# Local head's values kept 16 wide, and half of the norms moved to GpSimd, in a convolution, attention and expert kernel

**Trace summary.** One profiled execution on the slowest core, in us unless ns is written; L12 is line 12 of the kernel. 1 busy time (PEld: TensorE's weight loads), 2 busy tenths in 40 slices (PEclk: granted clock), 3 DMA queues, 4 the chain that ended last, 5 costly groups with the idle time before them and its releaser, 6 DMA issues.

```text
span 818.1 us, 19815 instructions
## 1 busy us (share of the span) xinstructions
PE 737.2 (90%) x5201; PEld 627.8 (77%) x5201; DVE 596.5 (73%) x1935; ACT 469.1 (57%) x1254; POOL 469.6 (57%) x525
## 2 busy tenths in 40 slices
PE   2999999378999999976999999999989999999992
PEld 1343333167999999866889898999989999999991
DVE  3698898766899998748677776646535656688885
ACT  4445542157777777545665556676665555666661
POOL 1111211036688999955377775777777764466662
PEclk9999999878999999989999999999999999999996
DMA  7221120120000000000211112433323322356664
GB/s 194 101 73 52 52 76 0 50 88 1 2 2 2 2 2 2 2 0 1 78 55 53 54 53 69 111 83 83 85 77 93 105 78 67 118 151 174 176 186 132
DMA packets 56087, 56.86 MB, mean 70 GB/s; under 512 B 10149, under 2 KB 47669, under 8 KB 55605
## 3 DMA queue, kind: packets, MB, share of 16 engines
q1 hardware_dynamic: 46416, 37.89, 16.6%
q0 software_dynamic: 8448, 17.45, 6.3%
q10 hardware_dynamic: 1124, 0.34, 0.2%
HBM read 32.95 MB, written 22.69 MB: 68 GB/s over the span
## 4 chain that ended last, share of the span: by engine, by line
PE 57%; DVE 12%; ACT 4%; issue 4%; DMA 1%; POOL 1%; DVEq 0%; SPq 0%; POOLq 0%; ACTq 0%
PE bank L1485 10%; PE bank L1457 5%; PE bank L1470 5%; PE bank L1459 5%; PE bank L1458 5%; PE bank L753 3%; PE bank L1795 2%; PE bank L787 2%; PE bank L1442 2%; PE bank L1751 2%; PE bank L816 2%; PE bank L818 2%; PE bank L817 2%; PE bank L794 2%; PE bank L759 1%
## 5 line engine op out<-in xcount | busy, mean ns | idle before, releaser
L1388 POOL DMA_INDIRECT mixed<-yt,sidx x136 | 131.3, 965 | 86.3 <-ACT yt L1543 52.7
L1485 PE MATMUL bank<-w2T,hmt 128*128 (+1 forms) x816 | 114.1, 276 | 0.0
L566 DVE TENSOR_TENSOR res<-bank,norm 128x512 f32<-128x512 f32 x144 | 91.5, 683 | 16.4 <-PE bank L369 13.3
L1485 PEld LDWEIGHTS bank<-w2T,hmt 128*128 128x128 f32 (+1 forms) x816 | 102.3, 192 | 0.1
L1562 DVE TENSOR_TENSOR hm<-bank,sl 128x342 f32<-128x342 f32 x136 | 69.8, 514 | 37.3 <-ACT sl L1510 33.6
L1556 DVE TENSOR_TENSOR xl<-bank,xh 128x128 fp32r<-128x128 f32 x136 | 39.4, 290 | 65.9 <-ACT xh L1505 63.3
L463 POOL TENSOR_TENSOR redu<-redu_full,redu 32x512 fp32r<-32x512 f32 x16 | 20.5, 1284 | 110.8 <-ACT redu L435 110.8
L1239 POOL DMA_INDIRECT xs<-hx,didx x64 | 62.1, 970 | 24.8 <-issue 18.6
L1510 ACT ACTIVATE sl<-bank 128x342 f32<-128x342 f32 x136 | 62.1, 457 | 16.7 <-PE bank L1459 6.1
L369 PEld LDWEIGHTS bank<-redu,w_taps 128*128 128x128 f32 x144 | 26.3, 194 | 57.9 <-DVE res L566 35.9
L369 PE MATMUL bank<-redu,w_taps 128*128 128x512 f32 x144 | 66.3, 508 | 4.4 <-DVE res L566 3.4
(11 more groups left out here) (283 smaller groups left out, 2079.1 us busy)
## 6 DMA issues: line engine op xcount, KB each, us to landing
xg<-xs SPq DMA_DIRECT2D x136, 65.0 KB
res<-mixed SPq DMA_DIRECT2D x14, 512.0 KB, 4.1
xcm<-in_x_by_channel SPq DMA_DIRECT2D x8, 512.0 KB, 5.0
tok<-in_x SPq DMA_DIRECT2D x8, 512.0 KB, 4.2
out<-tok SPq DMA_DIRECT2D x14, 256.0 KB
mixed<-yt,sidx POOLq DMA_INDIRECT x136
w2T<-in_L_ffn_w SPq DMA_DIRECT2D x1, 1536.0 KB, 6.6
raw<-in_L_ffn_w SPq DMA_DIRECT2D x1, 1368.0 KB, 6.1
```

Source lines behind the costliest of these rows:

```text
L566: dve.tensor_tensor(prod[t].rearrange("p (h w) -> p h w", w=SIDE), tapb[g % TB][:, :].rearrange("p (h w) -> p h w", w=SIDE), norm[s][:, 16 ...
L1388: pool.indirect_dma_start(mixed, bass.IndirectOffsetOnAxis(sidx[n % RY][:, :], 0), yt[n % RY][:, :], None).then_inc(scattered[n % RS], 16)
L1485: ins = pe.matmul(y_bank(n)[:, 0:P], hmt[n % 2][0:m, k, :], w2T[0:m, c], start=(k == 0), stop=(k == len(HT) - 1))
```

**Starting point.**

| what | us |
|---|---|
| median time | 816.09 |
| the profiled execution's own time | 819.88 |
| its span | 818.1 |
| busy in the span: PE / DVE / ACT / POOL | 737.2 / 596.5 / 469.1 / 469.6 |
| 250 to 260 us: PE / DVE / ACT / POOL busy | 10.00 / 9.07 / 7.61 / 9.92 |
| 340 to 350 us: PE / DVE / ACT / POOL busy | 7.46 / 9.38 / 3.86 / 7.55 |
| key turn to key turn (L773), start of one step to the next | 242.84 to 263.51 |
| eight turns of the keys (L773) in the chain | 0.87 |
| GpSimd L1000 and L1018, the two bias adds, each | 2.36 and 2.37 |
| GpSimd L1007 for the last image, from 336.83 | 5.94 |
| VectorE L118 and L119 in the chain at 342.85 and 345.17 | 2.29 and 2.28 |

**Reference program.**

```python
# x: (8, 32, 32, 128); 8 images of 1024 tokens, 8 heads of 16, 1 of them local
x = x + conv(group_norm(x))                     # per-pixel weights, 3x3
t = tokens(x)
def attn(x):
    h = layer_norm(x) * g1 + b1
    q, kv = h @ Wq.T, h @ Wkv.T                 # keys and values are the same
    # head 0: softmax over a window of 32 and its two neighbours
    lout = softmax(q0 @ kv0.T * 16 ** -0.5, window) @ kv0
    # heads 1 to 7: linear attention
    gout = (softmax(q, channels) * 16 ** -0.5) @ (softmax(kv, tokens).T @ kv)
    x = x + concat(lout, gout) @ Wproj.T + bproj
    return x + gelu(layer_norm2(x) @ W1.T + b1) @ W2.T + b2
t = t + attn(ln(t))
t = t + experts(ln(t))                          # top 2 of 8, silu(h1) * h3
```

**Modification.** The values of the local head are no longer multiplied by Wproj. Their 16 rows are turned from the middle image's q and k rows (V0), the local product (O0) writes 16 rows for each of four column groups, and ScalarE copies these into the 16 rows of `qcm` that held the local keys; the result is then one product per tile. The projection bias goes into the mix. GpSimd norms the second half of each image, its normalising is one operation for two tiles, its bias add is gone, and the down bias of the last two images is added later.

```diff
-                     (1, "S2"), (1, "S3"), (1, "MIX"), (0, "VW0"), (0, "VW1"), (0, "VW2"), (0, "KT0"), (0, "KT1"), (2, "Y0"), (2, "Y1")]
+                     (1, "S2"), (1, "S3"), (2, "O0"), (1, "V0"), (1, "MIX"), (0, "KT0"), (0, "KT1"), (2, "Y0"), (2, "Y1")]
...
+                    def turn_values(name):
+                        emptied(pe, "QST1", now)
+                        for j in range(BT + 1):
+                            ins = pe.transpose(bank(n, name)[:, j * HD:(j + 1) * HD], qcm[now % 2][0:HD, j * P:(j + 1) * P], ident[0:HD, 0:HD])
+                    def local(name):
+                        emptied(pe, "PT3", old)
+                        emptied(pe, "V0", old)
+                        for t in range(2):
+                            for m in range(BT // 2):
+                                o = bank(n, name)[m * WIN:m * WIN + HD, t * P:(t + 1) * P]
+                                pe.matmul(o, v0[old % 2][:, 2 * m + t, :], pta[:, 2 * m + t, :], start=True, stop=False, skip_group_check=True)
+                            for m in range(BT // 2):
+                                o = bank(n, name)[m * WIN:m * WIN + HD, t * P:(t + 1) * P]
+                                ins = pe.matmul(o, v0[old % 2][:, 2 * m + t + 1, :], ptb[:, 2 * m + t, :], start=False, stop=True,
+                                                skip_group_check=True)
...
-                            pe.matmul(o, qcm[old % 2][:, WIN + j * P:WIN + (j + 1) * P], mixs[old % 2][:, :], start=True, stop=False)
-                            pe.matmul(o, pta[:, j, :], vw[old % 3][:, j, :], start=False, stop=False)
-                            ins = pe.matmul(o, ptb[:, j, :], vw[old % 3][:, j + 1, :], start=False, stop=True)
+                            ins = pe.matmul(bank(n, name)[:, t * P:(t + 1) * P], qcm[old % 2][:, WIN + j * P:WIN + (j + 1) * P],
+                                            mixs[old % 2][:, :], start=True, stop=True)
...
+                    def local_out():
+                        done(act, "O0", old)
+                        done(act, "V0", old)
+                        for m in range(BT // 2):
+                            ins = act.activation(qcm[old % 2][0:HD, WIN + 2 * m * P:WIN + (2 * m + 2) * P],
+                                                 bank(n, "O0")[m * WIN:m * WIN + HD, 0:2 * P], ACT.Copy)
+                        read(2, ins)
...
                         q_exp(0)
                         q_exp(1)
+                    if old is not None:
+                        local_out()
                     if now is not None:
                         weights(2)
                         weights(3)
                     if new is not None:
                         q_exp(2)
                         q_exp(3)
-                        values_out(0)
-                        values_out(1)
-                        values_out(2)
+                    if now is not None:
+                        values_out()
+                    if new is not None:
                         keys_raised(0)
...
             def pool_program(pool, between):
+                def norm_second(i):
+                    if i >= 2:
+                        done(pool, "HT1", i - 2)
+                    for j in range(CT, BT):
+                        t = i * BT + j
+                        ins = pool.tensor_scalar(ht[i % 2][:, j, :], tok[:, t, :], sc_c[:, t:t + 1], sc_d[:, t:t + 1], ALU.mult, ALU.add)
+                    ins.then_inc(S["ht_ready1"], 1)
...
-                        pool.tensor_tensor(u[now % 2][:, :, :], u[now % 2][:, :, :],
-                                           bproj_row[:, :].rearrange("p (a c) -> p a c", a=1).to_broadcast([P, BT, P]),
-                                           ALU.add).then_inc(S["u_ready"], 1)
+                        ins.then_inc(S["u_ready"], 1)
...
-                        for j in (2 * m, 2 * m + 1):
-                            ins = pool.tensor_scalar(sm[now % 2][:, j, :], sm[now % 2][:, j, :], linv[:, j:j + 1], None, ALU.mult)
-                        ins.then_inc(S["s_ready"], 1)
+                        mine = sm[now % 2][:, 2 * m:2 * m + 2, :]
+                        pool.tensor_tensor(mine, mine, linv[:, 2 * m:2 * m + 2].rearrange("p (h a) -> p h a", a=1).to_broadcast([P, 2, SPAN]),
+                                           ALU.mult).then_inc(S["s_ready"], 1)
...
+                    if n + 2 < BATCH:
+                        norm_second(n + 2)
                     if now is not None:
                         residual()
-                    if old is not None:
+                    if old is not None and n < BATCH - 1:
                         add_down()
```

More of the change, by code:

```diff
@@ L166, in conv_attn_moe @@
         N1G, N1B, N2G, N2B, BRED, BUP = 0, 1, 2, 3, 4, 5
-        bproj_row = sb("bproj_row", [P, P])
+        bproj_head = sb("bproj_head", [P, P])
         bdown_row = sb("bdown_row", [P, P])
@@ L468, in step @@
                                 low_part((12, 15).index(g))
-                    pool.memset(norm[1][:, :, :], 0.0).then_inc(S["bordered"], 1)
+                    pool.memset(bproj_head[:, :], 0.0)
+                    pool.memset(norm[1][:, :, :], 0.0)
+                    pool.drain()
+                    pool.sem_inc(S["bordered"], 1)
                     pool.wait_ge(S["bordered"], 2)
@@ L665, in attention @@
         def attention(ph):
+            sm = [sb(f"sm{s}", [P, BT, SPAN], scope=ph) for s in range(2)]
+            pta = sb("pta", [P, BT, P], scope=ph)
+            ptb = sb("ptb", [P, BT, P], scope=ph)
             ht = [sb(f"ht{s}", [P, BT, P], scope=ph) for s in range(2)]
-            hcm = sb("hcm", [P, (BT + 1) * P], scope=ph)
+            hcm = sb("hcm", [P, PIX], scope=ph)
             u = [sb(f"u{s}", [P, BT, P], scope=ph) for s in range(2)]
             kvt = [sb(f"kvt{s}", [P, BT, P], scope=ph) for s in range(2)]
-            vw = [sb(f"vw{r}", [P, BT + 1, P], scope=ph) for r in range(3)]
+            v0 = [sb(f"v0{s}", [P, BT + 1, HD], scope=ph) for s in range(2)]
             qs = sb("qs", [P, BT, P], scope=ph)
-            qcm = [sb(f"qcm{s}", [P, PIX + 2 * WIN], scope=ph) for s in range(2)]
+            qcm = [sb(f"qcm{s}", [P, PIX + P], scope=ph) for s in range(2)]
             q0 = sb("q0", [P, PIX], scope=ph)
@@ L677, in attention @@
             ekt = sb("ekt", [P, BT, P], scope=ph)
-            sm = [sb(f"sm{s}", [P, BT, SPAN], scope=ph) for s in range(2)]
-            pta = sb("pta", [P, BT, P], scope=ph)
-            ptb = sb("ptb", [P, BT, P], scope=ph)
             ctxs = sb("ctxs", [P, P], scope=ph)
@@ L689, in attention @@
             kinv = sb("kinv", [P, 1], scope=ph)
+            linear_rows = sb("linear_rows", [P, 1], scope=ph)
+            local_rows = sb("local_rows", [P, 1], scope=ph)
             nmax = sb("nmax", [P, BT], scope=ph)
@@ L720, in bank @@
             def bank(n, name):
-                return banks[(n * len(ORDER) + [k for _, k in ORDER].index(name)) % 8]
+                return banks[(n * len(ORDER) + [k for _, k in ORDER].index(name) + 2) % 8]
             def done(eng, name, image):
@@ L743, in turn_h @@
                     def turn_h(name, c):
-                        w(pe, "ht_ready", 2 * new + c + 1)
+                        w(pe, f"ht_ready{c}", new + 1)
                         for j in range(CT):
@@ L755, in q_and_k @@
                         return ins
[L757 to L760, removed]
+                    def turn_values(name):
+                        emptied(pe, "QST1", now)
+                        for j in range(BT + 1):
+                            ins = pe.transpose(bank(n, name)[:, j * HD:(j + 1) * HD], qcm[now % 2][0:HD, j * P:(j + 1) * P], ident[0:HD, 0:HD])
+                        return ins
+                    def local(name):
[9 more added lines that the diff above has]
+                                                skip_group_check=True)
                         return ins
@@ L853, in step @@
                     job("S3", scores, 3)
+                    job("O0", local)
+                    job("V0", turn_values)
                     job("MIX", mix)
-                    job("VW0", values, 0)
-                    job("VW1", values, 1)
-                    job("VW2", values, 2)
                     job("KT0", turn_keys, 0)
@@ L878, in h_out @@
                         if new:
-                            done(act, "VW2", new - 1)
-                        read(0, act.activation(hcm[:, WIN + c * CHUNK:WIN + (c + 1) * CHUNK], bank(n, f"HT{c}")[:, :],
+                            done(act, "QK3", new - 1)
+                        read(0, act.activation(hcm[:, c * CHUNK:(c + 1) * CHUNK], bank(n, f"HT{c}")[:, :],
                                                ACT.Identity, bias=col[:, N1B:N1B + 1], scale=col[:, N1G:N1G + 1]))
@@ L893, in q_exp, with values_out @@
                         act.activation(qs[:, 2 * m:2 * m + 2, HD:P], qs[:, 2 * m:2 * m + 2, HD:P], ACT.Exp).then_inc(S["q_exp"], 1)
```

(40 more changed lines are left out.)

36 lines of the change are left out of this document (10 added, 26 removed).

**Predicted.** TensorE was taken to bound the attention at 20.67 us a step, then a ScalarE loop at 20.6 us. From 816.1 us, 1 (steps), 1.5 (first images) and 3 (last image) came off: about 811 us, range 803 to 822.

**Outcome.** The kernel now needs 1.1% more time.

The changed kernel takes 824.18 us (median of 4 runs, 822.87 to 824.73) against 815.58 us: a ratio of 1.0106, 95% interval 1.0075 to 1.0137. It is about 8.6 us slower, where I had forecast 811 us and a range that ends at 822. The profiled execution took 824.53 us, its span is 822.7 us. The profiled execution shown ahead of the prediction was 4 us over that kernel's median, so I compare with a second profile of the same kernel (815.58 us, span 813.8 us).

A forecast was written before the change was run, and what follows sets the result against it.

The forecast's parts named there:

- What bounds the attention, and how much TensorE is spared: Attention: TensorE is full at 20.67 us a step; the change cuts its own work to about 17.0 us.
- a loop through ScalarE then binds: Attention steps: key exponentials to scores 6.4 us, plus 7.0 and 7.2, make 20.6 us, saving about 1 us over six steps.
- One term: Attention, ScalarE: waiting for the local product and four copies of 0.27 us start the second scores' exponentials about 1.0 us later.
- The step that failed: Attention: TensorE comes about 3 us too early for the key exponentials and waits; six full steps still save 1 us or so.
- the two ends: About 1.5 us saved on VectorE's path into the first images, 3 us at the last image through GpSimd's adds.
- The strongest way to the other side: Attention: local products take 3.6 us without overlap, ScalarE's loop grows 2.7 us for six steps, 827 us; slower by over 0.3%: 0.20.

**Why the prediction was wrong.**

The main cause: in each step of the attention TensorE waits 2.97 us for ScalarE's key exponentials, ahead of the key turn (its transposes of those exponentials), and in some steps its clock falls to half speed behind that wait. Filling the wait with twelve products whose results are thrown away brought the changed kernel from 824.18 to 815.82 us (ratio to the kernel before 1.0106 and 0.9982), with every steady step (from the third key turn on) at 20.88 us. In the profiles the five whole steps there fell from 108.65 to 104.40 us by it, and the attention from its first to its eighth key turn by 5.0 us. Another 3.1 us of the gain lie in the expert stage, and that they come from the filling is not shown.

**What bounds the attention, and how much TensorE is spared: right.** I said that TensorE was full at 20.67 us a step and that its work would fall to about 17.0 us, as the sixteen narrow products lie over one another in four column groups. It fell to 17.6 us at full clock, and 96 records of 275 ns lie in 4.9 us. The Trainium skill, "TensorE: Matmul & The Clock Gate", Part 3, says that products on different 32x32 tiles run in the array at the same time; the trace agrees, with groups of four starting about 0.22 us apart.

**That a loop through ScalarE then binds: right, to 0.3 us.** I added the loop up as 20.6 us, with TensorE waiting about 3 us for the key exponentials. The undisturbed steps are 20.88 us with a wait of 2.97 us. The 0.3 us decide the sign: the steps at full clock are 0.2 us longer than before, where I had them a little shorter. One term was small: the second scores' exponentials came 1.42 us later against the scores, not 1.0 us, as ScalarE's four copies take 1.54 us. Moving these copies behind the exponentials, with the wait that this opens filled, gave 19.80 us a step and 811.67 us.

**The step that failed: the wait was priced at nothing.** TensorE "comes for them about 3 us too early and waits", and "Over six full steps this saves 1 us or so". All my durations were those of a TensorE that never pauses. With the pause, the granted clock was 0.50, the level of 1.2 GHz, in the 4 us behind one wait, and 0.87 to 0.92 over the steps that had such a stretch; these took up to 23.05 us. Five whole steps took 103.63 us in the kernel before, 108.65 us in the changed kernel, and 104.40 us in the changed kernel with the wait filled. Of the 5.0 us lost there, 4.25 are thus the clock and 0.8 the longer loop. In the kernel before, TensorE was busy in every microsecond of its steady steps and the granted clock there was 1.00; it fell in the first steps of the stage only, where TensorE had waited 3.51 us (0.57 in the 4 us behind). The Trainium skill, "TensorE: Matmul & The Clock Gate", Part 1, says that "the default state is throttled, and activity releases the throttle", and names two levels; the granted clocks of 0.50 and 1.00 agree.

**A second step that failed: the two ends, put at 4.5 us.** I counted 1.5 us at the start and 3 us at the last image, and neither came. The first key turn was at 177.3 us, in the kernel before at 176.4; from the eighth key turn to the MLP's first down product it was 37.3 us, before 36.7 us. So with the wait filled the kernel was back at the time of the kernel before, 815.82 us, and not at 811. The GpSimd and VectorE part alone, put into the kernel before, took 813.29 us, 3.0 us less than its partner runs: nothing at the start, and at the last image GpSimd's first norm for the MLP 3 us earlier, where two small operations of VectorE fell from 2.3 us to 0.19 us each once GpSimd's adds no longer lay over them. Taken out of the changed kernel, the same part cost 0.8 us by the medians and 2.9 us by the ratios, with overlapping intervals, so its worth there is open. Two things stand against it in the changed kernel: GpSimd's last normalising waits 3.85 us behind the later exponentials, and its adds lie over two other operations of VectorE, of 1.12 and 2.42 us. Why the start gave nothing is open.

**The strongest way to the other side: wrong cause.** I named local products that do not overlap, 827 us. They overlap; the time still came out near there by another way.

**A second loss that I did not see at all: 3.0 us in the expert stage,** where one tile's transfer was waited for 2.4 us in place of 1.2 us, with a granted clock of 0.82 to 0.84 behind it. The stage took 293.2 us with the attention's wait filled. But it also took 293.4 us with that wait open, when only the GpSimd part was taken back, and 296.8 and 295.2 us in two profiles of the reordered kernel of 803.84 us, whose steady attention steps ran at full clock. There the tile was waited for 2.65 us in one execution and 1.54 us in the other. So this wait varies from one execution to the next; whether the change has a share in it is not shown. In the reordered kernel, filling this one wait held the clock at 1.00 but gained no time.

**What was not seen either:** the kernel before had little to gain from TensorE alone. With its sixteen local products left out altogether it took 814.18 us, ratio 0.9976, with its steady steps at full clock; its other engines' order needed 20.1 to 21.2 us a step. The narrow values paid only once the order was changed too: with the local product ahead of the second scores, the key maximum ahead of the query sums, those and GpSimd's query scaling ahead of the second normalising, and the norm ahead of the query shifts, the changed kernel took 803.84 us, ratio 0.9863, with 18.44 us a step. These orders without the narrow values were not run.

**What to carry to other kernels.**

Taking work from a full engine buys no more than the next loop allows, so add that loop up first, and then give the wait that opens a price of its own: here 2.97 us of TensorE's idle time cost up to 2.2 us more of a step by the clock. Work without use in the wait is a quick test of that price (5.0 us in the attention here); the cure is to change orders until no engine waits long, which was worth 20 us against the changed kernel. Move every job of the loop together: two of my reorderings gained next to nothing, one because another wait took the place of the old one, one because the norm had been left behind.

**What the runs showed of the hardware.**

- The clock does not fall after each wait of the same length. Behind waits of 2.97 us it fell in three of the changed kernel's last five full steps and stayed at 1.00 in the other two; with up to 2.0 us and with 1.5 us in other kernels' steady steps it stayed up. But at the second key turn of the stage it was 0.71 over 4 us behind a wait of 1.88 us (changed kernel, wait filled with twelve products), and in two executions of the reordered kernel 0.61 behind 2.44 us and 1.00 behind 2.46 us. At one expert tile it was 0.66 over 5 us behind a wait of 1.5 us.
- Four products of 128x16 in four column groups took the time of one of 128x128: such a group and a single wide product each start 0.22 us behind the one ahead.
- VectorE's norm of four tiles took 1.10 us, and 2.55 us beside GpSimd operations with two tensor inputs; two 128x48 operations took 2.29 and 2.27 us beside GpSimd's 2.35 us adds, each ending with one of them, and 0.19 us without. The Trainium skill, "GPSIMD Engine Reference", section 1, says that GpSimd's SBUF interfaces are shared with VectorE, with contention for some kinds of VectorE instruction; these rows show such contention, and not which kinds have it.
